# Last stage's LayerNorm, quantised MLP and store in one block; causal weights folded in the first attention

### What does this kernel compute?

```python
def _layernorm(x, eps=1e-05): return (x - mean(x)) / sqrt(var(x) + eps)      # along the 128 features

def _L0_ffn_ref(...):                       # six layers of local attention and a gated MLP with its own LayerNorm
    ...
def _L1_attn_ref(x, Wc_down, Wq_up, Wkv_up, Wc_proj):   # causal, one key/value head of 8
    latent = x @ Wc_down                                 # 128 -> 64
    q, kv = latent @ Wq_up, latent @ Wkv_up              # 64 -> 128 and 64 -> 16
    ...
def _L1_ffn_ref(x, w_gate, w_up, w_down):               # 128 -> 352 -> 128
    def fp4_quant_dequant(x):                            # blocks of 16 features
        scale = max(max(abs(xb)) / 6.0, 1e-12)
        idx = searchsorted(_MID, abs(xb / scale))
        return _GRID[idx] * sign(xb) * scale
    h = silu(fp4_linear(x, w_gate)) * fp4_linear(x, w_up)
    return fp4_linear(h, w_down)                         # fp4_linear quantises x and w

x = L0_attn_x                                            # (4, 1024, 128)
x = x + _L0_attn_ref(_layernorm(x), ...)
x = x + _L0_ffn_ref(_layernorm(x), ...)
x = x + _L1_attn_ref(_layernorm(x), ...)
x = x + _L1_ffn_ref(_layernorm(x), ...)
```

### Which lines change?

The four blocks of the last stage become one. Matmuls with a tile of tokens as the stationary operand and the centring matrix as the moving one give centred tokens with tokens on the partitions. The variance is a sum along the free axis on VectorE; GpSimd takes the power of -1/2, and VectorE multiplies the blocks' tops and the inverse scales by it. The quantised tokens are turned back by TensorE and copied by ScalarE, and the projections read that copy. The down projection runs per tile, and each tile is stored by its own DMA. The last pair's second dequantising product goes from GpSimd to VectorE. The folded weights of the causal attention are computed in the first attention's prologue and kept in SBUF. In the local layers the matmul that spreads 1/sqrt becomes a transpose.

```diff
 # first attention, head_projection
+        sp.dma_start(down_t[:, :], d["a1_w_down_t"]).then_inc(fold_loaded, 16)
+        sp.dma_start(up[:, :], d["a1_w_up"]).then_inc(fold_loaded, 16)
...
             mm.then_inc(ms_ready[u], 1)
+        pe.wait_ge(fold_loaded, 32)
+        pe.matmul(pA[0][:, 0:FOLD], down_t[:, :], up[:, :], start=True, stop=True).then_inc(through_ps, 1)
...
             mm.then_inc(rms_spread[u], 1)
+        pe.wait_ge(later_loaded, 32)
+        pe.wait_ge(through_ready, 1)
+        pe.matmul(pA[1][:, 0:FOLD], center[:, :], through[:, :], start=True, stop=True).then_inc(folded_ps, 1)
+        pe.wait_ge(folded_ready, 1)
...
             act.activation(rms_sb[:, u], ms[:, u], ACT.Sqrt).then_inc(rms_ready[u], 1)
+        act.wait_ge(through_ps, 1)
+        act.activation(through[:, :], pA[0][:, 0:FOLD], ACT.Copy).then_inc(through_ready, 1)
         for u in range(2):
             for k, s in enumerate((1, 0)):
                 act.wait_ge(qkn_ready[u], k + 1)
                 act.activation(high[:, u, s], qkn[:, u, s], ACT.Copy).then_inc(hi_ready[u], 1)
+        act.wait_ge(folded_ps, 1)
+        act.activation(folded[:, :], pA[1][:, 0:FOLD], ACT.Copy).then_inc(folded_ready, 1)
 # causal attention, latent_projection: the same products leave tensor, vector, scalar and sync
-        pe.wait_ge(loaded, 32)
-        pe.matmul(pW[0][:, 0:FOLD], down_t[:, :], up[:, :], start=True, stop=True).then_inc(through_ps, 1)
         for u in range(2):
             pe.wait_ge(sq_ready, u + 1)
             for t in range(CH // P):
                 k = u * CH // P + t
                 mm = pe.matmul(pVar[u][:, k:k + 1], sq[:, u, t * P:(t + 1) * P], ones_mean[:, 0:1], start=True, stop=True)
             mm.then_inc(var_ready, 1)
-        pe.wait_ge(through_ready, 1)
-        pe.matmul(pW[1][:, 0:FOLD], center[:, :], through[:, :], start=True, stop=True).then_inc(folded_ps, 1)
-        pe.wait_ge(folded_ready, 1)
-        for u in range(2):
             pe.matmul(pK[u][0:HD, :], folded[:, P:P + HD], XR[:, cols(u)], start=True, stop=True).then_inc(k_ps, 1)
 # local layers, norm
-                            mm = pe.matmul(pF[:, FC + t * P:FC + (t + 1) * P], rs[:, t:t + 1].to_broadcast([P, P]), ident[:, :],
-                                           start=True, stop=True)
+                            mm = pe.transpose(pF[:, FC + t * P:FC + (t + 1) * P], rs[:, t:t + 1].to_broadcast([P, P]), ident[:, :])
 # last stage, fp4_mlp (one block in place of four)
+        @block.sync
+        def _(sp):
+            for i in range(N):
+                for u in range(2):
+                    sp.wait_ge(added, 2 * i + u + 1)
+                    sp.dma_start(out_t[:, tile_cols(i, u)], XQ[:, tile_cols(i, u)]).then_inc(out_stored, 16)
+            sp.wait_ge(out_stored, 32 * N)
         @block.tensor
         def _(pe):
             for u in range(2):
+                for t in range(PER):
+                    mm = pe.matmul(pC[u][:, t * P:(t + 1) * P], XQ[:, tile_cols(u, t)], center[:, :], start=True, stop=True)
+                mm.then_inc(centred[u], 1)
             for i in range(3):
                 for t in range(FIT):
                     mm = pe.transpose(pW[i][:, t * P:(t + 1) * P], w_deq[:, i, t * P:(t + 1) * P], ident[:, :])
                 mm.then_inc(w_turned, 1)
+            pe.wait_ge(w_ready, 3)
             for i in range(N):
+                pe.wait_ge(qx.done[i], 1)
+                for t in range(PER):
+                    mm = pe.transpose(pB[i][:, t * P:(t + 1) * P], qx.deq[:, i, t * P:(t + 1) * P], ident[:, :])
+                mm.then_inc(back_t[i], 1)
+                pe.wait_ge(back[i], 1)
                 for u in range(2):
                     pe.wait_ge(h_r[u], i)
+                    pe.matmul(pG[u][:, 0:FI], xq[:, i, u * P:(u + 1) * P], w_gate[:, 0:FI], start=True, stop=True)
+                    pe.matmul(pU[u][:, 0:FI], xq[:, i, u * P:(u + 1) * P], w_up[:, 0:FI], start=True, stop=True).then_inc(gate_up[u], 1)
+            for i in range(N):
                 for u in range(2):
...
                 for u in range(2):
                     pe.wait_ge(hid_r[u], i + 1)
+                    pe.wait_ge(added, max(2 * i + u - 1, 0))
+                    for t in range(FIT):
+                        R = FIROWS[t]
+                        mm = pe.matmul(pO[u][:, 0:P], w_down[0:R, t], hid[0:R, t, u], start=(t == 0), stop=(t == FIT - 1))
+                    mm.then_inc(out_r[u], 1)
         @block.scalar
...
+            def take_back(i):
+                act.wait_ge(back_t[i], 1)
+                act.activation(xq[:, i], pB[i][:, 0:QC], ACT.Copy).then_inc(back[i], 1)
+            for u in range(2):
+                act.wait_ge(centred[u], 1)
+                act.activation(sq[:, u], pC[u][:, 0:QC], ACT.Square).then_inc(sq_ready[u], 1)
             for i, dst in enumerate(weights):
                 act.wait_ge(w_turned, i + 1)
                 act.activation(dst, pW[i][:, 0:FIT * P], ACT.Copy).then_inc(w_ready, 1)
+            fp4_scalar(act, qx, 0, (0, 1))
+            take_back(0)
+            take_back(1)
             gates(0)
...
         @block.gpsimd
...
         @block.vector
         def _(dve):
+            for u in range(2):
+                dve.wait_ge(sq_ready[u], 1)
+                dve.tensor_reduce(var[:, u], sq[:, u].rearrange("p (t n) -> p t n", n=P), AX.X, ALU.add).then_inc(var_ready[u], 1)
...
+            for u in range(2):
+                dve.tensor_reduce(qx.top[:, u], blocks(pC[u][:, 0:QC]), AX.X, ALU.max, apply_absolute_value=True).then_inc(top_ready[u], 1)
+            dve.wait_ge(rs_ready, 1)
...
+            for u in range(2):
+                dve.wait_ge(factor_ready[u], 1)
+                dve.tensor_tensor(blocks(qx.xn[:, u]), blocks(pC[u][:, 0:QC]), bcast_last(factor[:, u], QB), ALU.mult).then_inc(qx.xn_r[u], 1)
+            fp4_steps(dve, qx, 0, (0, 1))
...
+                if i == N - 1:
+                    dve.wait_ge(h_t[1], i)
+                    fp4_value(dve, qh, i, 1)
+                    for k in range(N):
+                        for u in range(2):
+                            add_out(k, u)
```

### Where does the old version spend its time?

One profiled execution on the slowest core, in us unless ns is written; L12 is line 12 of the kernel. 1 busy time (PEld: TensorE's weight loads), 2 busy tenths in 40 slices (PEclk: granted clock), 3 DMA queues, 4 the chain that ended last, 5 costly groups with the idle time before them and its releaser, 6 DMA issues. The chain is left out here.

```text
span 1415.6 us, 32302 instructions; the slowest of 8 cores (1409.4 to 1415.6 us)
## 1 busy us (share of the span) xinstructions
PE 1291.4 (91%) x12233; PEld 873.7 (62%) x12233; DVE 1133.8 (80%) x1834; ACT 924.1 (65%) x1597; POOL 882.1 (62%) x457
## 2 busy tenths in 40 slices
PE   7999998568999999999999999999999997899944
PEld 5433333246777777777777777777777775444422
DVE  3988884288999999999999999999999983466236
ACT  3466667357877788877777777778877772224512
POOL 3235220288998999889988998899888870100012
PEclk8599999879999999999999999999999998569965
DMA  2000000334453445444545454445444431100000
GB/s 62 16 9 17 10 10 2 94 101 98 102 123 91 103 95 127 94 106 106 129 102 105 99 123 92 98 96 129 93 87 91 91 91 31 32 11 10 2 2 7
DMA packets 228793, 102.09 MB, mean 72 GB/s; under 512 B 210672, under 2 KB 213616, under 8 KB 228512
## 3 DMA queue, kind: packets, MB, share of 16 engines
q1 hardware_dynamic: 228448, 99.43, 30.7%
q0 software_dynamic: 192, 0.59, 0.1%
HBM read 71.41 MB, written 25.56 MB: 69 GB/s over the span
## 5 line engine op out<-in xcount | busy, mean ns | idle before, releaser
L1612 POOL TENSOR_TENSOR lt_rn<-lt_ssg,lt_mhalf 128x16 f32<-128x16 f32 x96 | 278.2, 2903 | 35.8 <-DVE lt_ssg L1712 33.2
L1620 POOL TENSOR_TENSOR lw_rot_c<-lw_qn,lt_tab_g 128x1024 f32<-128x1024 f32 x96 | 266.3, 2774 | 0.0
L683 DVE TENSOR_REDUCE att_row_max<-att_pM 128x1 f32<-128x512 f32 (+1 forms) x352 | 214.2, 658 | 54.2 <-PE att_pM L472 30.2
L610 ACT ACTIVATE att_PT<-att_pS 128x1024 f32<-128x1024 f32 (+3 forms) x192 | 166.8, 916 | 93.0 <-PE att_pS L557 52.2
L1730 DVE TENSOR_TENSOR lt_rot_s<-lw_qn,lt_tab_g 128x512 f32<-128x512 f32 x192 | 193.6, 1049 | 3.6
L632 POOL CAST att_shift_parts<-att_shift 16x128 fp32r<-16x128 f32 x12 | 3.4, 280 | 252.1 <-DVE att_shift L693 252.1
L1277 PE MATMUL lt_pP<-lw_w_hi,lt_x_hi 128*128 128x512 f32 x288 | 146.7, 509 | 11.8 <-DVE lw_w_lo L1677 7.4
L1719 DVE TENSOR_TENSOR lw_qn<-lt_raw,lt_rn 128x1024 f32<-128x1024 f32 x96 | 155.2, 1617 | 0.7 <-POOL lt_rn L1612 0.7
L1636 POOL TENSOR_TENSOR lt_rot_s<-lt_rot_s,lw_rot_c 128x1024 f32<-128x1024 f32 x48 | 140.4, 2926 | 7.4 <-DVE lt_rot_s L1730 0.6
L1704 DVE TENSOR_REDUCE lt_ss<-lt_sq 128x8 f32<-128x512 f32 x192 | 128.2, 668 | 10.4 <-ACT lt_sq L1469 8.9
L472 PE MATMUL att_pM<-att_KS,att_QX 128*128 128x512 f32 (+1 forms) x296 | 120.6, 477 | 4.3 <-DVE att_row_max L683 3.0
(11 more groups left out here) (294 smaller groups left out, 2712.1 us busy)
## 6 DMA issues: line engine op xcount, KB each, us to landing
lw_v_blk<-lt_v SPq DMA_DIRECT2D x384, 128.0 KB, 4.3
lt_v<-lt_v_sb SPq DMA_DIRECT2D x48, 512.0 KB, 5.0
lw_stage<-l_wqkv SPq DMA_DIRECT2D x30, 256.0 KB, 3.4
lw_w_o<-l_wo SPq DMA_DIRECT2D x6, 512.0 KB, 5.3
att_QX<-att_QS SPq DMA_DIRECT2D x40, 64.0 KB, 2.0
lw_w<-l_w SPq DMA_DIRECT2D x6, 341.0 KB, 5.1
lw_w<-l_w SPq DMA_DIRECT2D x6, 192.0 KB, 5.6
lw_qn<-l_wqkv SPq DMA_DIRECT2D x4, 256.0 KB, 3.9
```

Of the source, the lines that this page charges most:

```text
L610: act.activation(PT[:, (2 * i + h) % 4, :, c0:CH], pS[h][:, :, c0:CH], ACT.Exp).then_inc(exps, 1)
L683: dve.tensor_reduce(row_max[:, j * QSLOT + qt, kh:kh + 1], bank[:, 0:width], AX.X, ALU.max).then_inc(slot_read, 1)
L1612: pool.tensor_tensor(rn[:, side], ssg[:, side], mhalf[:, :].to_broadcast([P, LH]), ALU.pow).then_inc(rn_ready, 1)
L1620: pool.tensor_tensor(rot_c[:, side], qn[:, side], bcast_mid(tab_g[:, 0, side, :], LH), ALU.mult).then_inc(rot_c_ready, 1)
```

### How fast was the old version?

| what | before |
|---|---|
| median of 3 runs (lowest to highest) | 1415.71 us (1415.0 to 1430.1) |
| the profiled execution: its time, its span | 1417.39 us, 1415.6 us |
| busy share of the span: TensorE, VectorE, ScalarE, GpSimd | 91%, 80%, 65%, 62% |
| 420 to 1180 us (760 us in the local layers): TensorE, VectorE, GpSimd busy | 742.42, 705.85, 656.73 us |
| granted TensorE clock there | 1.00 |
| 1353 to 1416 us (63 us, the last stage): TensorE, VectorE busy | 26.14, 32.13 us |
| granted TensorE clock in 1353 to 1364, 1364 to 1377, 1377 to 1394, 1394 to 1416 | 0.56, 0.63, 0.70, 0.50 |

### What happened to the run time?

New time over old: 0.994, so faster.

| what | before | changed |
|---|---|---|
| median of 20 runs each, in one comparison (lowest to highest) | 1425.88 us (1413.38 to 1552.99) | 1413.95 us (1405.21 to 1537.32) |
| ratio, with its 95% interval | | 0.994 (0.9916 to 0.9965) |
| the profiled execution: its time, its span | 1417.39 us, 1415.6 us | 1420.11 us, 1418.1 us |
| busy share of the span: TensorE, VectorE, ScalarE, GpSimd | 91%, 80%, 65%, 62% | 92%, 80%, 65%, 62% |

The account below looks back on a forecast made before the run. It took the last stage to be bound by a chain of small dependent operations and the local layers by TensorE, 98% busy. Gains of 7 + 1.6 + 4.5 less 0.5 made 12.6 us, so 1403 us, range 1397 to 1410.

Parts of the forecast that it names:

- The main cause: the last stage as one chain: Last stage, from about 1355 us: small dependent operations, every link removed counts in full; the stage gains about 7 us.
- The first quantising multiply: Last stage: reached at about 1361.2 us instead of 1367.29, 6 us less, with a copy, turn, spread and block border gone.
- a border and the tile copies: Last stage, between the first quantisation and the projections: both go, saving about 2 us.
- The second product of the first pair: Last stage: comes 7.6 us after the projections start instead of 4.9, ScalarE's second copy back waiting for TensorE; loses 2.7.
- The end, with the down projection and the store: End of the last stage: down projection begins about 0.8 us sooner, half by half; the store loses its border, 0.9.
- The folded weights: Causal attention's prologue: keys at 1217.91 us waited for these weights; computing them earlier saves about 1.6 us.
- the wait for the folded copy: First attention: TensorE waits for this copy behind four ScalarE copies, a loss of about 0.5 us.
- The local layers: Spread as turns has 48 pieces instead of 96, 5.5 us of TensorE time, of which 4.5 counted as gain.
- TensorE is busy 98% of the time: Local layers: the stated ground for counting 4.5 us of the spread's 5.5 us of TensorE time as gain.
- The range: Whole kernel: 1397 to 1410 us around 1403; chances 0.36 faster by over 1%, 0.61 within 1%, 0.03 slower by over 1%.

### Why was the prediction right in the last stage and wrong in the local layers?

The forecast was 1403 us from 1415.71, a ratio of 0.991, with a range of 1397 to 1410 us. The measured median, 1413.95 us, lies above the range; the measured ratio is 0.994, with an interval of 0.9916 to 0.9965. By stage the kernel gained 6.7 us in the last stage, 1.6 in the causal prologue and 1.4 in the local layers, and lost 0.6 in the first attention: 9.1 us, where 12.6 were forecast; the ratio gives 8.5 us of 1415.71. The rest of the causal attention, which the change doesn't touch, was some 2 us shorter besides in the profiles; that goes with the granted clock, which stood at 0.50 (1.2 GHz) for 33.6 us or more there on five cores of the kernel before and for at most 32.7 us on every core of the changed one. It wasn't forecast, and no run shows that the change brings it about.

**The main cause: the last stage as one chain. Right.** The step said that the stage is a chain of small dependent operations in which every link counts in full, and that it would gain 7 us. It went from 60.2 to 53.5 us, 6.7 us. With the new last stage alone this stage took 53.4 us and the kernel 1409.3 us, ratio 0.9928 (0.9886 to 0.997), as much as the whole change gives, within the intervals. The parts came as follows:

- The first quantising multiply was to come 6 us sooner. It comes 5.4 us after the stage's first matmul instead of 11.9, that is 6.5 sooner.
- From there to the first projection a border and the tile copies were to save 2 us. It is 8.8 us instead of 10.9.
- The second product of the first pair (SiLU times the up projection) was to lose 2.7 us because ScalarE's second copy of the turned tokens, its table load and SiLU come behind the first projections. It lost 3.2 (8.1 us after the first projection instead of 4.9). With both halves of the tokens turned back before the first projections it came 2.5 us sooner on cores with a like clock, so the cause named is the right one.
- The end, with the down projection and the store, was to gain 1.7 us and gained 1.3.

**The folded weights. Right in direction, near in size by the mix of clocks.** Computing them in the first attention was to save 1.6 us in the causal prologue, where the keys waited for them. In the five kernels that do so the prologue took 16.6 us on average, in the two that don't 18.0 and 17.9: 1.4 us. But this is a mean of two cases. On cores whose granted clock came back to 1.00 within 5 us of the prologue's first matmul, it took 14.3 us with the early fold (19 cores) and 17.3 without (11 cores), 3.0 less. On cores where the clock stayed at 0.50 for 11.7 us or more, it took 18.6 (21 cores) and 19.4 (5 cores), 0.7 less, though the keys came 3.9 us sooner. So the single figure of the forecast fits the average and neither case. Why the late return is more frequent in the kernels with the early fold isn't shown.

In the first attention the wait for the folded copy was to cost 0.5 us. It took 267.9 us instead of 267.3, but it also took 267.9 with the last stage alone, which has no edit there, so this cost can't be told from zero. With the early fold as the only change the kernel took 1423.32 us against 1424.85, ratio 0.9989 (0.9946 to 1.0032).

**The local layers. Wrong.** The step that failed is "TensorE is busy 98% of the time", from which it was concluded that 5.5 us of saved TensorE time would give 4.5 us. (The 98% were read from 420 to 1180 us; over the whole stage it is 885 of 941 us on core 3, 94%.) The pieces were saved: the spread of 1/sqrt, a transpose in place of a matmul, has 48 in place of 96, and the next matmul follows it by 0.22 us in place of 0.45, which over 22 of 24 chunks is 5.0 us per core. But the stage went only from 940.8 to 939.4 us. TensorE's instructions in the two kernels, side by side and as means of eight cores, give 2.5 us back at the turns (transposes) of the exponentials, 1.2 at the turns of the normalised mix, and 0.85 at the centring matmul of the MLP's norm. TensorE came to them earlier, and their operands, which ScalarE and VectorE write, didn't.

Two runs, of one execution each, show that waits, and not the amount of TensorE's work, set the pace there. With one line of ScalarE moved, so that the exponential comes ahead of a read, and no TensorE work taken away, the local layers took 925.5 us, 14 us less. The wait inside the exponentials' turns, which had grown from 6.1 to 8.1 us on core 3 with the change, was gone. So was nearly all of VectorE's wait for the same exponentials, 9.3 us on that core from 420 to 1160 us, so that the run doesn't say on which of the two engines the 14 us hung. With the same line moved and the old spread the local layers took 926.5 us (on another chip), so that the 48 pieces were worth about 1.0 us there. Of their 5.0 us 4.1 were given back at the turns of the normalised mix, which wait for VectorE. Whether VectorE's chain as a whole sets the pace of the stage stays open.

In the profile TensorE counted as busy through most of these waits. On core 3 its busy time in the stage was 885.3 us before, 886.3 with the 48 pieces gone, and 875.2 with ScalarE's line moved as well; its idle time was 56.0, 53.9 and 49.2. The busy ends of matmuls are modelled, and waits of 0.2 to 0.5 us between matmuls of one stream disappear in them. The Trainium skill, "Perfetto Trace Analysis", section "Identifying the Most-Contended Engine", says that the matmul busy share isn't a good measure of how close TensorE is to its limit, since its instructions are pipelined. This trace agrees: 742.42 of 760 us busy, and yet 14 us of the stage went with a line of ScalarE.

**The range. Too tight for what it rested on.** It was given in absolute time, 1397 to 1410 us, from a median of 3 runs, 1415.71. The same kernel had a median of 1425.88 us over 20 runs, 10.2 us more; most of the 11 us between the forecast and the measured median comes with this starting value. In the changed kernel's profile four cores have a granted clock of about 0.81 in the first attention for 116 to 120 us in all, which costs them some 13 us (279.9 to 281.9 us in the first attention instead of 267.9), and the slowest core is the time. No profile of the kernel before caught this, but its runs have core records of as low a mean clock (0.9255 or less) about as often, 17 of 96 against 19 of 144. That this is what lies between its two medians is argued from there and not shown. As a ratio the forecast misses by 0.003, and the local layers' 3.1 us missing from 4.5 are 0.002 of it. The chance given to a gain of more than 1% (0.36) was less than that to a change within 1% (0.61), which is what came.

### What carries over to other kernels?

Before saved work on the busiest engine is counted as time, look at what its next instructions in order wait for: a matmul engine at 98% turned 5.0 us of saved work into 1.4, and one line of another engine's order was worth 14. At the end of a program, where one small operation waits for the other, add up the links by their durations; that gave 7 us and 6.7 were measured. Forecast and compare by ratio or by stage, core by core, when the time is the slowest of eight cores and their clocks vary.

### What did the runs show of the hardware?

- In the first attention the granted TensorE clock of some cores is about 0.81 for 112 to 120 us in all, a level between the two of 1.2 GHz (0.50) and 2.4 GHz (1.00). It was cores 0, 1, 4 and 5 in the changed kernel's profile, cores 2 and 3 with the fold alone, and none in the other five profiles. The Trainium skill, "TensorE: Matmul & The Clock Gate", Part 1, has this state as a peak-current limiter, 13/16 of the clock, which takes the whole die once three of its cores run dense matmuls and holds while the load lasts. The level agrees (0.80 in the stretch from 70 to 180 us). The extent doesn't in these profiles: two cores of a die had it while the other two of the same die stood at about 1.00, and it ended at about 180 us while the matmuls went on (80.47 us busy of the next 85 on core 4, at 1.00); the measurement decides.
- The causal prologue has two lengths by the moment at which the clock returns to 2.4 GHz. In the changed kernel it took 14.0 to 14.5 us on the four cores where the clock was back within 3.1 to 4.1 us of its first matmul, and 18.1 to 19.3 on the other four, where that took 11.8 to 12.9 us. In the same kernel, in the 5 us from 1210, core 3 had a granted clock of 0.92 and issued 23 matmuls, and core 7, at 0.50 (1.2 GHz), 15. The spread over cores is larger than the 1.4 us that the fold is worth in the mean.
- A transpose of a broadcast column against the identity shows as one piece in the trace, where the float32 matmul with the same operands shows as two, each 0.27 us long. The pieces overlap: two pieces more delay the next matmul by 0.23 us.
